# Routing places and shares worked out behind the last mLSTM head, in a decoder layer with a mixture of experts

### Which function is being tuned?

```python
x = _layernorm(x + attention(x, Wq, Wk, Wv, Wo))            # 16 heads of 32, 4 key heads, rope
x = _layernorm(x + mlstm(x, ctx, ctx, Wi, bi, Wf, bf, ln))  # 16 heads, decay matrix, norm of each head
# the mixture
logits = flat @ router_w.T
scores = softmax(logits)
_, topk_idx = top_k(logits + router_bias, 2)
topk_scores = take_along_axis(scores, topk_idx)
topk_scores = topk_scores / topk_scores.sum(-1)
out = sum_e combine[:, e] * ((silu(flat @ Wu[e]) * (flat @ Wg[e])) @ Wd[e])
out = out + (silu(flat @ Su) * (flat @ Sg)) @ Sd
x = _layernorm(x + out)
```

### Which lines change?

VectorE works out the places behind the product of the last mLSTM head, no longer behind head 3, and the shares between the second and the third average of the attention (behind the places where a turn has no attention), no longer behind head 9. ScalarE's exponential of the shares goes from behind head 7 to behind the squares of the mLSTM output. GpSimd sends the pairs as the last thing of its turn, no longer ahead of the load of the context rows; the last turn keeps its order. The scaled logits and the ranks get tiles of their own. The projected queries and keys now lie in the space of `hid` and `sq`, so ScalarE waits for `x2` before it writes them. The weights of the gates are 64 columns wide, no longer padded to 128.

```diff
-        gw_hi = sb("gw_hi", [P, 2 * KC, P], F32R)
-        gw_lo = sb("gw_lo", [P, 2 * KC, P], F32R)
+        gw_hi = sb("gw_hi", [P, 2 * KC, 2 * GR], F32R)
+        gw_lo = sb("gw_lo", [P, 2 * KC, 2 * GR], F32R)
...
-        qk_sb = sb("qk_sb", [P, ST, QKH, HD])
...
-        hid = sb("hid", [P, ST, H, HD])
-        sq = sb("sq", [P, ST, H, HD])
+        hid_sq = sb("hid_sq", [P, 2, ST * H * HD])
+        hid, sq = (hid_sq[:, q, :].rearrange("p (t h d) -> p t h d", h=H, d=HD) for q in range(2))
+        qk_sb = hid_sq[:, :, :].rearrange("p a n -> p (a n)")[:, 2 * QKH * ROT:2 * QKH * ROT + ST * QKH * HD]\
+            .rearrange("p (t h d) -> p t h d", h=QKH, d=HD)
...
-        scored, ranks = (hid_flat[:, ST * H * HD - q * TOPK * ST * E:ST * H * HD - (q - 1) * TOPK * ST * E]
-                         .rearrange("p (k t e) -> p k t e", k=TOPK, e=E) for q in (1, 2))
+        scored, ranks = sb("scored", [P, TOPK, ST, E]), sb("ranks", [P, TOPK, ST, E])
...
-                if w is not None:
+                def send_pairs():
                     wait(pool, pairs_done, w, 1, rest=rest)
                     for t in range(ST):
                         for k in range(TOPK):
                             pool.indirect_dma_start(out=ids_dram, ...)
+
+                if b is None and y is None:
+                    send_pairs()
...
                     if more:
                         pool.dma_start(x_sb[:, :, :], one(x_v, b + 1)).then_inc(x_in.sem, 16)
+                if w is not None and y is not None:
+                    send_pairs()
...
                         wait(act, qkT_ready, b, 0)
                         wait(act, av_pair, b, 0)
+                        if w is not None:
+                            wait(act, x2_done, w, ST)
...
-                        if h == SHARES_AT - 2 and w is not None:
-                            exp_gap()
...
                         if i == 1 and y is not None:
                             take_hid(1)
                             square()
+                            if w is not None:
+                                exp_gap()
...
-                        if w is not None and h == PLACES_AT:
-                            place_rows()
-                        if w is not None and h == SHARES_AT:
-                            place_shares()
...
+                    if w is not None:
+                        place_rows()
+                        if b is None:
+                            place_shares()
...
                     average(1)
+                    if w is not None:
+                        place_shares()
                     average(2)
                     average(3)
...
-                                ins = nc.tensor.matmul(ps[:, 5, 0:S], wt[:, KC * side + c, :], v[:, c, :],
+                                ins = nc.tensor.matmul(ps[0:2 * GR, 5, 0:S], wt[:, KC * side + c, :], v[:, c, :],
```

More of the change, by code:

```diff
@@ L247, in attention_and_mlstm @@
         gw_raw = weighted_flat[:, 0:6 * KC * H].rearrange("p (k g h) -> p k g h", g=2, h=H)
-        gw_f = hT[:, :, :].rearrange("p c (a n) -> p (c a) n", n=P)
+        gw_f = hT[:, 0:2, :].rearrange("p c (a n) -> p (c a) n", n=2 * GR)
         ps = ctx.enter_context(nc.psum_tensor("ps", [P, 8, 512], F32))
@@ L320, in attention_and_mlstm @@
         FIRST_NUM, FIRST_HID = 10, 13
-        RANKS_AT, PLACES_AT, SHARES_AT = 1, 3, 9
+        RANKS_AT = 1
         def scored_beside(h):
```

### Where does the old version spend its time?

How to read it: one execution, slowest core, us unless ns; L and a number is a source line. 1 busy time by engine, 2 the same in 40 slices (tenths; PEclk the granted TensorE clock), 3 DMA queues, 4 the chain that set the end, 5 groups by cost and what they waited for, 6 DMA issues and landing times. The chain is left out here.

```text
span 2115.3 us, 35701 instructions
## 1 busy us (share of the span) xinstructions
PE 1875.8 (89%) x11010; PEld 1185.9 (56%) x11011; DVE 1197.2 (57%) x2474; ACT 650.3 (31%) x1358; POOL 693.2 (33%) x754
## 2 busy tenths in 40 slices
PE   3879999998989999899999989898969999999990
PEld 2456575756657575666657566564744444444540
DVE  2567766766776676676676667777442222222224
ACT  1142433324243332424233242433402222221224
POOL 3124133332413333242323224232133444444430
PEclk7789999999999999999999999999989999999995
DMA  7153242334424233433424344342233667655549
GB/s 270 43 124 103 48 117 71 87 96 101 113 46 117 67 90 91 101 102 61 117 60 97 85 101 107 63 98 61 63 138 68 149 151 172 151 122 140 90 77 330
DMA packets 151847, 226.95 MB, mean 107 GB/s; under 512 B 32448, under 2 KB 107200, under 8 KB 149056
## 3 DMA queue, kind: packets, MB, share of 16 engines
q1 hardware_dynamic: 101616, 132.94, 24.3%
q0 software_dynamic: 38336, 92.38, 18.5%
q10 hardware_dynamic: 11792, 0.61, 0.4%
HBM read 94.70 MB, written 48.83 MB: 68 GB/s over the span
## 5 line engine op out<-in xcount | busy, mean ns | idle before, releaser
L1554 PE MATMUL ps<-ug_w,rowsT 128*128 x640 | 292.8, 601 | 7.9 <-SPq L1403 4.5
L1554 PEld LDWEIGHTS ps<-ug_w,rowsT 128*128 128x128 f32 x640 | 123.0, 193 | 163.8 <-issue 163.8
L1443 POOL DMA_INDIRECT sum_rows<-y_sb,pairs x80 | 127.3, 1591 | 249.2 <-DVE y_sb L1521 134.4
L948 DVE SCALAR_TENSOR_TENSOR weighted<-ps,decay 128x384 f32<-128x384 f32 x256 | 140.3, 553 | 83.8 <-PE ps L1169 68.2
L976 DVE RECIPROCAL arden<-ps 128x256 f32<-128x256 f32 x64 | 112.5, 1758 | 132.0 <-PE ps L1300 128.4
L1043 PE MATMUL ps<-wqkv_sb,xT_sb 128*128 128x256 f32 (+1 forms) x512 | 172.7, 491 | 15.5 <-ACT maskr_sb L524 15.5
L1509 DVE SCALAR_TENSOR_TENSOR silu<-tanh,ps 128x256 f32<-128x256 f32 x80 | 33.7, 421 | 251.9 <-ACT tanh L1464 248.9
L931 DVE TENSOR_REDUCE smax<-ps 128x2 f32<-128x512 f32 x256 | 164.1, 682 | 17.5 <-PE ps L1226 17.4
L476 POOL DMA_INDIRECT routed_ids<-pair_w,pos_w x64 | 64.0, 1000 | 325.4 <-DVE pair_w L747 289.7
L641 ACT ACTIVATE probs<-ps 128x1024 f32<-128x1024 f32 x128 | 130.4, 1024 | 107.7 <-PE ps L1277 107.7
L620 ACT ACTIVATE decay<-ps,g_col 128x256 f32<-128x256 f32 x256 | 121.3, 474 | 136.5 <-PE ps L1152 87.1
(11 more groups left out here) (253 smaller groups left out, 3846.9 us busy)
## 6 DMA issues: line engine op xcount, KB each, us to landing
q_stack<-qkT_hi SPq DMA_DIRECT2D x128, 128.0 KB, 3.7
mk_stack<-ctxT_hi SPq DMA_DIRECT2D x128, 128.0 KB, 4.8
mq_stack<-qkT_hi SPq DMA_DIRECT2D x128, 128.0 KB, 2.4
ug_w<-in_expert_ug SPq DMA_DIRECT2D x16, 1024.0 KB, 6.2
xT_sb<-in_xT SPq DMA_DIRECT2D x16, 512.0 KB, 3.3
x_sb<-in_x POOLq DMA_DIRECT2D x16, 512.0 KB, 4.0
ctxT_sb<-in_ctxT POOLq DMA_DIRECT2D x16, 512.0 KB, 3.6
q_stack<-qkT_lo SPq DMA_DIRECT2D x64, 128.0 KB, 4.4
```

The costliest lines, as they stand in the source:

```text
L948: nc.vector.scalar_tensor_tensor(weighted[:, h % 4, :], ps[:, qk2_bank(h), 0:384], SCALE, decay[:, h % 2, :], ALU.mult, ALU.mult).then_inc ...
L1443: pool.indirect_dma_start(out=sum_dram, out_offset=bass.IndirectOffsetOnAxis(ap=tables.pairs[:, m, 0:1], axis=0), in_=y_sb[:, m % W, :], i ...
L1554: ins = nc.tensor.matmul(ps[:, 2 + k % 2, :], rowsT[:, k % 2, c, :], ug_w[:, bass.ds(slot, 1), c, :].rearrange("p o n -> p (o n)"), start= ...
```

### How long did it take before?

| | before |
|---|---|
| time, median of 3 (lowest to highest) | 2114.82 us (2111.46 to 2117.41) |
| profiled execution, its own time | 2116.89 us |
| its span | 2115.3 us |
| busy: TensorE, VectorE, ScalarE, GpSimd | 89%, 57%, 31%, 33% |
| granted TensorE clock, mean | 0.953 |
| one turn (a head's product at 1050.20 us, the same one at 1142.48 us) | 92.3 us |

### What was expected?

VectorE was taken to pace TensorE in the sixteen mLSTM heads, and TensorE to pace VectorE behind them. 15 x (0.8 + 0.2 - 0.1) = 13.5 us off 2114.8 gave 2101 us, range 2090 to 2112.

### Faster or slower?

New time over old: 1.009, so slower.

The changed kernel takes 2132.17 us (median of 10 runs, 2129.96 to 2135.99) against 2113.3 us before (10 runs, 2107.57 to 2119.56): a ratio of 1.009, 95% interval 1.0074 to 1.0106. It is slower by 0.9%.

A forecast was written before the change was run, and what follows sets the result against it.

The forecast's parts named there:

- so that is absorbed as well: Start of next turn: GpSimd's four sends, about 5 us, delay the centring, but its 7.54 us wait for the gates covers that.
- The places and the shares in the heads: mLSTM heads: of 2.84 us for places about 0.8 come back, of 0.64 for shares about 0.2; about 1.0 us a turn.
- What was put back: Attention averages: places free in VectorE's 7.18 us wait; shares push VectorE by 0.65 us, absorbed by its 2.12 us wait.
- the 0.1 to 0.2 us a turn for the exponential: ScalarE's exponential of the share, moved in front of the third pair, may cost TensorE 0.1 to 0.2 us.
- the narrower gate weights: Gate product with 64 output rows: same columns to stream, so no change in its time.
- The shorter prologue: Before the first turn's heads: with 64 gate output rows, perhaps half a microsecond saved once.
- The rival named: TensorE paces heads, nothing returns; shares delay output product 0.65 us a turn, 10 in all: 2125 us; slower by over 0.3%: 0.06.

### Why was the prediction wrong?

Forecast were 2101 us, 0.6% faster; measured were 2132.2 us, 0.9% slower.

**The main cause.** GpSimd's four sends of pairs now stand at the end of its turn, and push its centring of the context in the next turn: in the turn looked at the load of x ahead of it went from 1018.78 to 1029.10 us, the centring from 1019.56 to 1035.36 us, so it comes 5.5 us later. GpSimd's subtractions then run at the same time as VectorE's routing work in front of the gates, and VectorE's instructions on operands in SBUF last until their partner has ended: the rotated queries' addition 2.04 us instead of 0.49, the two one-hot instructions 2.65 instead of 0.49. The gates are 3.63 us later, ScalarE's chain behind them too, TensorE waits 3.36 us instead of 0.49 in the shared expert, and its clock falls to 1.2 GHz behind that wait, in twelve of thirteen turns. With that one part of the change alone put into the kernel before, the work between the heads took 56.6 us more and the kernel 2145.6 us instead of 2114.6; with all of the change but that part it took 2076.4 us, against 2114.6 us before. The changed kernel with only GpSimd's rounding of the context held back until the gates' absolute value was out took 2077.1 us, although the addition still took 2.03 us there: the collision that cost is the one with the one-hot instructions.

The Trainium skill, in "SBUF — State Buffer", section "SBUF: two separate sides", says that VectorE and GpSimd share one pair of ports as "an exclusive lock, not a bandwidth split": an instruction of VectorE in a two-port mode and any of GpSimd exclude each other for the whole instruction, and so do one of VectorE with two SBUF inputs and one of GpSimd that reads SBUF. The trace agrees: the stretched one-hot pair ends 0.35 us behind GpSimd's subtraction, while the first step of the gates, which reads PSUM, took 0.47 us in the kernel before, with GpSimd's copy of the context beside it, and 0.47 us in the changed kernel, with nothing of GpSimd's beside it.

**The step that failed: "so that is absorbed as well", of the sends.** The forecast saw that the sends delay the centring by about 5 us and that GpSimd had 7.54 us of waiting behind it. As a matter of dependencies this is right: in the changed kernel GpSimd still waits, 1.54 us, and the trace shows no wait for the centred context. But an engine's idle time was taken for free time for all. The centring was moved under VectorE's routing chain, and the sum has no term for two engines that exclude each other, although the kernel before showed one: the gates' step at 1034.47 took 2.43 us, against 0.28 us in the changed kernel, with GpSimd's 2.41 us subtraction beside it.

**The places and the shares in the heads: right.** Forecast was about 1.0 us a turn off the heads, 0.8 for the places and 0.2 for the shares, of 3.5 us of VectorE's work. Between the kernel before with only the sends moved to the end of GpSimd's turn, and the changed kernel, a turn's heads went from 24.9 to 23.9 us, the sum of 15 turns from 366.6 to 353.4 us: 13.2 us. TensorE's queued work was the limit for the rest, as said: VectorE now waits 1.27 us for it ahead of head 4.

**What was put back: right.** The places fell into VectorE's wait ahead of the first average, of which 4.4 us are left in most turns. The shares push the averages, and VectorE still waits 1.56 us for TensorE at its last addition in most turns (2.12 before). With places, shares, exponential and tiles as changed, but the sends elsewhere, the sum between the heads was 985.3 us against 986.8 us before, so the 0.1 to 0.2 us a turn for the exponential did not show in the sum (a usual turn has 65.54 us there and had 65.46), and the narrower gate weights cost nothing. The shorter prologue did not show: the first heads began 2.5 us later in the changed kernel (124.55 against 122.08 us), and 2 us later in the changed kernel with the sends elsewhere (124.18) and in the one with the rounding held back (124.07). Why is open.

**What was missed on the other side.** That the sends leave the heads was priced at nothing. It gave 1.34 us a turn at head 12, 20 us over 15 turns, and 26.8 us in sum: most of the rest lies in four turns whose heads had a stretch of low clock before, and whether the sends had a part in that is not shown. So the change had three large terms, about -13 us for places and shares, -27 us for the heads without the sends, +53 us for the sends at the turn's start; only the first was in the sum.

**The rival named was not the one that came.** It had the heads give nothing back, and the shares between the averages hold the output product back by 0.65 us a turn. The heads gave 13.2 us for places and shares, and what lies between the heads took no longer once the sends stood elsewhere.

### What carries over to other kernels?

Where GpSimd and VectorE both do elementwise work in SBUF, an idle stretch of GpSimd isn't free by itself: before its work is moved, even by a few microseconds, lay its instructions over VectorE's and look for those of VectorE that are many times longer than the same shape elsewhere. If they must meet, let them meet on an instruction that nobody waits for: one wait that held GpSimd back brought 55 us here. The same four sends went with 53 us more between the heads, with up to 27 us more in them, or with nothing, by the place where they stood.

### What did the runs show of the hardware that was not expected?

- Four indirect transfers of GpSimd, issued from 1064.92 to 1069.83 us beside heads 10 to 12, made head 12 wait 2.18 us for TensorE; without them 0.84 us. The profile has 128 packets and 0.00 MB for them, and TensorE waits for none of them. TensorE's product for head 12 ended at 1069.37 us by the modelled end and VectorE began at 1070.81, ScalarE 1.5 us behind the transposes that it waited for; with the sends elsewhere both began within 0.1 us of those ends. Removing them shows the cost; what they hold up was not found out.
- The same wait of 3.36 us in TensorE was followed by the half clock in the changed kernel (eight matmuls in 3.57 us) and not in the kernel before with only the sends moved (1.99 us), where the clock was low behind the heads (0.64 on average over 6 us). In the kernel before, four of fifteen turns had heads of 27.6 to 27.9 us and not 26.3; in the one looked at, its granted clock was 0.88 over the heads.
- A conversion of four numbers per partition took 0.70 us and not 0.17 ahead of the one-hot pair, while GpSimd converted the context: a small size is no protection. But not every instruction is held: the index search at 1043.21, beside the same conversion of GpSimd, took its usual 0.17 us.
